# Batch 3's queries, keys and values are scaled and rounded one stage earlier

**Profile.** How to read it: one execution, slowest core, us unless ns; L and a number is a source line. 1 busy time by engine, 2 the same in 40 slices (tenths; PEclk the granted TensorE clock), 3 DMA queues, 4 the chain that set the end, 5 groups by cost and what they waited for, 6 DMA issues and landing times.

```text
span 250.3 us, 4091 instructions
## 1 busy us (share of the span) xinstructions
PE 221.2 (88%) x1383; PEld 159.3 (64%) x1383; DVE 195.3 (78%) x591; ACT 118.4 (47%) x210; POOL 94.0 (38%) x99
## 2 busy tenths in 40 slices
PE   7899997898778699898899998988988999899990
PEld 2454665643345377676656686856567999799980
DVE  5299689999799679999997999999957888552114
ACT  2443465888689740126963646456814410113100
POOL 8400047475067122522622523249651235210721
PEclk9999999999999999999999999999999999989998
DMA  5899000000000105000010050000001500006001
GB/s 150 237 347 292 18 11 14 18 3 0 0 3 16 30 4 190 0 0 0 7 38 8 18 195 21 3 1 0 3 0 24 190 22 0 3 1 230 3 0 42
DMA packets 12206, 13.38 MB, mean 53 GB/s; under 512 B 2445, under 2 KB 11418, under 8 KB 11674
## 3 DMA queue, kind: packets, MB, share of 16 engines
q1 hardware_dynamic: 12186, 13.13, 16.9%
HBM read 11.18 MB, written 1.09 MB: 49 GB/s over the span
## 4 chain that ended last, share of the span: by engine, by line
PE 62%; DVE 23%; ACT 7%; issue 6%; POOL 1%; POOLq 0%; DVEq 0%; ACTq 0%
PE MU L1259 11%; PE MG L1259 9%; DVE negm L849 6%; PE AV L1218 4%; PE MU L1272 4%; PE SA L1184 3%; PE SA L1272 3%; DVE work L788 3%; ACT wgu_expo_silu L608 3%; DVE top L783 3%; PE MG L1272 3%; PE ST L1203 3%; PE AV L1098 3%; PE AV L1289 2%; PE MG L1133 2%
## 5 line engine op out<-in xcount | busy, mean ns | idle before, releaser
L608 ACT ACTIVATE wgu_expo_silu<-ST,cexp 128x512 f32<-128x512 f32 x64 | 39.9, 684 | 10.8 <-PE ST L1203 10.7
L469 POOL TENSOR_TENSOR wd_hid<-hid,cb 128x512 f32<-128x512 f32 x20 | 25.2, 1274 | 47.3 <-DMA cb<-comb_dram 25.2
L849 DVE TENSOR_REDUCE negm<-SA 128x2 f32<-128x512 f32 x64 | 41.0, 682 | 1.9 <-PE SA L1184 1.7
L636 ACT ACTIVATE wgu_expo_silu<-MG 128x512 f32<-128x512 f32 x20 | 11.9, 597 | 51.7 <-PE MG L1259 51.7
L416 POOL TENSOR_TENSOR qs<-qs,qm 128x512 f32<-128x512 f32 x11 | 14.2, 1291 | 56.2 <-DVE qm L830 56.2
L1203 PE MATMUL ST<-qx,kmask 128*128 128x256 bf16 x128 | 22.8, 275 | 8.4 <-ACT wgu_expo_silu L608 6.6
L1184 PE MATMUL SA<-kmask,qx 128*128 128x512 bf16 x64 | 22.5, 382 | 5.1 <-DVE negm L849 4.8
L928 DVE TENSOR_TENSOR hid<-MU,wgu_expo_silu 128x512 f32<-128x512 f32 x20 | 13.8, 689 | 16.9 <-PE MU L1259 16.7
L783 DVE MAX8 top<-work 128x8 f32<-128x256 f32 x72 | 26.7, 413 | 0.0
L446 POOL TENSOR_TENSOR rstd<-vare,halfneg 128x2 f32<-128x2 f32 (+1 forms) x16 | 10.2, 638 | 44.0 <-DVE vare L873 44.0
L788 DVE MATCH_REPLACE8 work<-top,work 128x256 f32<-128x256 f32 x64 | 25.7, 409 | 0.0
(11 more groups left out here) (208 smaller groups left out, 492.8 us busy)
## 6 DMA issues: line engine op xcount, KB each, us to landing
cb<-comb_dram SPq DMA_DIRECT2D x4, 1152.0 KB, 5.8
x_sb<-in_x_dram SPq DMA_DIRECT2D x2, 512.0 KB, 4.9
wgu_expo_silu<-in_L_ffn_w_gate_dram SPq DMA_DIRECT2D x1, 1024.0 KB, 9.5
wgu_expo_silu<-in_L_ffn_w_up_dram SPq DMA_DIRECT2D x1, 1024.0 KB, 8.3
wd_hid<-in_L_ffn_w_down_dram SPq DMA_DIRECT2D x2, 512.0 KB, 5.8
out_dram<-yo SPq DMA_DIRECT2D x8, 128.0 KB, 1.8
wqkv_avT_attn<-in_L_attn_W_qkv_dram SPq DMA_DIRECT2D x1, 512.0 KB, 4.6
kmask<-k SPq DMA_DIRECT2D x32, 16.0 KB, 1.8
```

The lines of the kernel that those rows point to most:

```text
L469: pool.tensor_tensor(hid[:, 2 * f:2 * f + 2, :], hid1[:, n % RING, :, :], weight, ALU.mult).then_inc(hid_done, 1)
L608: release(act.activation(expo[:, h % ER, :, :], src[:, :].rearrange("p (t s) -> p t s", t=QT), ACT.Exp, scale=cexp[:, 0:1]), ("st", b, h))
L849: release(dve.tensor_reduce(negm[:, t, h:h + 2], src[:, :].rearrange("p (h s) -> p h s", h=2), AX.X, ALU.max, negate=True), ("s", b, i))
```

**Old kernel.**

| | before |
|---|---|
| time, median of 3 (lowest to highest) | 252.89 us (252.16 to 252.93) |
| profiled execution | 252.11 us, span 250.3 us |
| TensorE busy, matmul | 221.2 us (88%) |
| VectorE (DVE) busy | 195.3 us (78%) |
| ScalarE (ACT) busy | 118.4 us (47%) |
| GpSimd (POOL) busy | 94.0 us (38%) |
| batch 0's expert stage | 89.8 to 113.4 us |
| batch 1's score stage | 113.4 to 138.5 us |
| batch 1's expert stage | 138.5 to 161.8 us |

**Task.**

```python
def act_quant(x):
    scale = jnp.max(jnp.abs(x)) / FP8_MAX
    q = (x / scale).astype(jnp.float8_e4m3fn)
    return (q, scale)
qkv = jnp.einsum('bsh,hf->bsf', x, W_qkv)          # 16 heads of 16 channels
q8, q_scale = act_quant(q)
k8, k_scale = act_quant(k)
scores = einsum(q8, k8) * (q_scale * k_scale) / sqrt(hd)
attn = softmax(scores)
v8, v_scale = act_quant(v)
out = einsum(attn, v8) * v_scale @ W_out + b_out
x = layernorm(x + out)
# a learned adjacency: sim = QK of ctx_512, the 76 largest of each row kept, added to x, layernorm
# experts: router, top 2 of 8 experts of width 128, one shared expert of width 256
x = layernorm(x + experts(x))
```

**Change tried.** With B = 4 batches, the steps for batch 2 stay where they were. Those for batch 3 leave batch 1's score stage (loop pass b = 1) and stand in batch 0's expert stage: on ScalarE behind the silus of f = 1 (keys, queries) and f = 3 (values), on VectorE behind `hidden` of f = 1, 2 and 3, and on GpSimd behind `weigh_hidden` of f = 2, 3 and 4. The kinds are 1 for keys, 0 for queries and 2 for values. TensorE's and the DMA queue's programs are as before.

```diff
--- before.py
+++ after.py
@@ -489,9 +489,9 @@
                                        ALU.subtract).then_inc(wlow_done, 1)
 
             for b in range(B):
-                if b + 2 < B:
-                    on_grid(b + 2, 1)
-                    on_grid(b + 2, 0)
+                if b == 0:
+                    on_grid(2, 1)
+                    on_grid(2, 0)
                 if b == SPLIT:
                     full(pool, ("g", b - 1, NP2 - 1))
                     full(pool, ("u", b - 1, NP2 - 1))
@@ -505,10 +505,12 @@
                 if b > 0:
                     for t in range(QT):
                         shift_out(b - 1, t)
-                if b + 2 < B:
-                    on_grid(b + 2, 2)
+                if b == 0:
+                    on_grid(2, 2)
                 for f in range(NP2):
                     weigh_hidden(b, f)
+                    if b == 0 and f > 1:
+                        on_grid(3, (1, 0, 2)[f - 2])
                     if b + 2 == B and f == 2:
                         inv_std(0, B)
             for t in range(QT):
@@ -686,9 +688,9 @@
             for b in range(B):
                 nxt, second = b + 1 < B, b + 2 < B
 
-                if second:
-                    scale_qkv(b + 2, 1)
-                    scale_qkv(b + 2, 0)
+                if b == 0:
+                    scale_qkv(2, 1)
+                    scale_qkv(2, 0)
                 if nxt:
                     exponentials(b + 1, 0, 4)
                 if nxt:
@@ -704,8 +706,8 @@
                     exponentials(b + 1, 6, 8)
                 if nxt:
                     tanh_sim(b + 1)
-                if second:
-                    scale_qkv(b + 2, 2)
+                if b == 0:
+                    scale_qkv(2, 2)
                 if nxt:
                     weigh_sim(b + 1)
                 if b == 0:
@@ -741,6 +743,11 @@
                         for n in range(NWG * (f - 1) // (NP2 - 1), NWG * f // (NP2 - 1)):
                             high_weights(n)
                     silus(b, f)
+                    if b == 0 and f == 1:
+                        scale_qkv(3, 1)
+                        scale_qkv(3, 0)
+                    if b == 0 and f == 3:
+                        scale_qkv(3, 2)
                     if b >= 1 and f <= QT:
                         norm_out(b - 1, f - 1)
                     if b + 2 == B and f == 1:
@@ -1039,9 +1046,9 @@
                     topk_rounds(b, last_round if before else 9, ROUNDS)
                     adjacency(b)
                 last_round = cuts[2] + NP2 - 1
-                if second:
-                    rounders(b + 2, 1)
-                    rounders(b + 2, 0)
+                if b == 0:
+                    rounders(2, 1)
+                    rounders(2, 0)
                 if nxt:
                     topk_rounds(b + 1, cuts[0], cuts[1])
                     residual1(b)
@@ -1058,8 +1065,8 @@
                 router_weights(b, found)
                 if before:
                     experts_out(b - 1, 1)
-                if second:
-                    rounders(b + 2, 2)
+                if b == 0:
+                    rounders(2, 2)
                 if nxt:
                     topk_rounds(b + 1, cuts[1] + 1, cuts[2])
                 if nxt and not second:
@@ -1069,6 +1076,8 @@
                     if second:
                         row_maxima(b + 2, cuts_s[2 * f], cuts_s[2 * f + 1])
                     hidden(b, f)
+                    if b == 0 and f > 0 and f < 4:
+                        rounders(3, (1, 0, 2)[f - 1])
                     if second and f == 2:
                         split_maxima(b + 2, 0)
                     if second:
```

**Predicted.** VectorE was taken to bound batch 0's expert stage: 4.7 us of growth less 1.5 us given back, 3.2 us more; as some stalls may fall on existing waits, 255.3 us was predicted, range 252.6 to 257.6 us.

**After the run.** Change in run time: +2.1%.

The changed kernel took 258.32 us (median of nine, 256.52 to 258.85) against 252.44 us before: a ratio of 1.0212, 95% interval 1.0176 to 1.0247. The profiled execution of after took 258.09 us with a span of 256.3 us, against 252.11 and 250.3 us before.

A forecast was written before the change was run, and what follows sets the result against it.

The forecast's parts named there:

- The direction: Whole kernel: slower by over 0.3% at chance 0.78, within 0.3% at 0.12, faster by over 0.3% at 0.10.
- The stage is bound by VectorE and pays for what is added: Batch 0's expert stage: VectorE at 5.00 of 5.00 between 105 and 110 us, so added work is paid nearly in full.
- Bare work of 2.4 us: Batch 0's expert stage: three added pairs of rounders on VectorE, 0.79 us each when undisturbed, 2.4 us.
- Stalls of 0.9 us for each pair: Behind `hidden` in batch 0's expert stage: VectorE's pairs stall beside GpSimd's work, about 0.9 us each, 2.7 us.
- 0.4 us of slack: Batch 0's expert stage: VectorE's own slack, about 0.4 us, taken off the added work and stalls.
- a stage longer by 4.7 us: Batch 0's expert stage: added pairs and stalls less VectorE's slack make it grow by some 4.7 us.
- GpSimd's moved additions would add to the stalls: Batch 0's expert stage: two more GpSimd operations behind three weighings, counted within stalls of about 0.9 us for each pair.
- 0.8 us taken off the time: Whole kernel: some stalls may fall on waits that exist already, so the likeliest time was put at 255.3 us.
- 0.6 us given back in batch 1's score stage: Batch 1's score stage: two pairs removed, 2.6 us of VectorE, but TensorE waited only 0.38 us; about 0.6 us back.
- 0.9 us behind it: Start of batch 1's expert stage: the third pair leaves where VectorE and TensorE are matched; may give 0.9 us.

**Why the prediction was wrong.**

The direction was right; the time, 255.3 us with a range to 257.6, was not: the kernel took 258.32 us. The main cause of the measured slowdown is that VectorE makes batch 3's rounding constants in a stage that had no VectorE time left, at places where GpSimd is at work. Three pairs of operations that need 0.79 us each took 6.19 us, and batch 0's expert stage grew from 21.43 to 26.80 us. Two runs show it. With these pairs left out and everything else moved, the stage took 21.42 us and the kernel 250.73 us against 252.13. With the pairs in front of `hidden`, VectorE's operation whose end starts GpSimd's weighing, they hardly met GpSimd; the stage took 22.90 us and the kernel 253.99 us.

Point by point:

- The stage is bound by VectorE and pays for what is added. Right: VectorE was busy for 4.93 to 4.99 us of every 5, and TensorE waited for row maxima up to 2.20 us at a time.
- Bare work of 2.4 us. Right: three undisturbed pairs took 2.37 us when they stood in front of `hidden`.
- Stalls of 0.9 us for each pair, 2.7 us in all. Right in kind, too small: 1.90, 0.96 and 0.96 us, 3.8 in all. The prediction counted one GpSimd operation for each pair, but behind the first `hidden` two weighings stand back to back, since both were held until a DMA brought the router's weights; they ran from 99.67 to 102.34 us, and both operations of the pair waited. The extra 1.1 us could have been read from the timeline of before, where the two weighings stand as one entry of 2.50 us.
- With 0.4 us of slack taken off, a stage longer by 4.7 us. It grew by 5.37 us; 6.19 us less 5.37 us leaves a slack of 0.8 us.
- GpSimd's moved additions would add to the stalls. They cost about 1.1 us of the 5.37: with them alone put back, the stage took 25.72 us. They did not lengthen the pairs, which already waited for the weighing, but made the small operations behind the second pair (the split of the row maxima) wait.
- 0.8 us taken off the time, since some stalls might fall on waits that exist already (252.89 us, the time before as then known, plus 3.2 is 256.1, and the forecast said 255.3). Such a wait existed: the split of the maxima waited for the weighing before the change, 1.26 us for one operation. Behind the second pair it no longer met the weighing, but it waited for GpSimd's moved addition instead, 1.24 us, and no saving of this kind shows in the stage.
- 0.6 us given back in batch 1's score stage and 0.9 us behind it. Too much: 0.22 and 0.53 us. In the score stage the wait of 0.38 us for VectorE's chain ended, and VectorE then stood idle for 2.84 us before the router, where it had been idle for 1.35; TensorE is nearly full in that stage, and its waits of 0.86 and 0.32 us there are for ScalarE's exponentials, which the change leaves as they were. 2.6 us taken from VectorE there were worth a tenth of that.
- A term that was missing: TensorE's granted clock. The prediction put it at nothing and gave no reason. In the profile of after it fell to 1.2 GHz near 190 us, and TensorE's stretch from the transposes of batch 2's `x` to those of its router weights `comb` took 9.61 us, not 8.00.

The sum as it came out in the profiles: 5.37 less 0.75, plus 1.61 for the clock, less 0.2 of small differences, is 6.0 us. The first two make 4.6 us and do not hang on the clock. The forecast had 4.7 less 1.5 less 0.8 in their place, or 2.4 us. The step that failed most is the clock (1.6 us); then the 0.8 us that was taken off and the give-back (0.8 us each), and the growth of the stage (0.7 us, from 1.1 us more of stalls and 0.4 us more of slack). An estimate without the fall is 258.1 less 1.6, or 256.5 us, which lies inside the range: the forecast had the mechanism, and left the clock out.

Why the clock fell is open. One and the same kernel, the one with the pairs in front of `hidden`, showed the fall near 190 us in one profile (9.55 us) and not in another (7.99 us), so a single profile cannot put it down to the change. With nothing moved and only spare work of the same kind added, the fall was there too (9.62 us); with GpSimd's additions alone put back, the stretch took 8.00 us. But it is not shown to be mere chance either: by the mean granted clock all 12 executions of the changed kernel were at 0.985 or lower, and only 6 of 14 of the kernel before. With the spare work all four were at 0.984 to 0.986; with the additions put back three of four were at 0.990 or 0.991. The change thus seems to make a low clock more likely, by a way that no run shows, and only the profiles show where it lay. Nor does the mean clock fix the time: three of the changed kernel's 12 executions took 256.5 to 257.1 us at 0.980 to 0.985, where the others took 258.1 to 258.9 us.

On the wait itself, the Trainium skill, "SBUF — State Buffer", section "Who interferes with whom", states that VectorE and GpSimd share a pair of SBUF ports. By it a VectorE instruction contends with GpSimd for them in a two-port mode, which `tensor_scalar` and `cast` can enter, or when it has two SBUF inputs while GpSimd reads SBUF; a reduction on this chip does not; and the loser blocks for the other's whole instruction. The traces agree in these rows: an operation of 0.43 us took 1.37 us beside one of 1.38 us, a `tensor_tensor` with two SBUF inputs of 16 columns took 1.26 us beside a weighing of 1.27 us, and reductions stayed at 0.68 us each.

**What to carry to other kernels.**

Before work is moved onto a shared engine, look at what the neighbour does at that very place: the same two VectorE operations cost 0.79 us in front of the instruction that wakes GpSimd and 1.75 to 2.69 us behind it. An engine's busy share in the stage left is no measure of what leaving is worth; 2.6 us off VectorE's chain gave 0.22 us, because TensorE had waited for its end for only 0.38 us. And where a kernel has places at which the clock may fall, compare two profiles stage by stage, and the mean granted clock of all timed executions, before a difference of 1.6 us is given to the change or to chance.

**What the runs showed of the hardware.**

- A wait of VectorE for GpSimd shows as a longer instruction, not as idle time: VectorE counts as busy for 4.97 of 5 us while it completes 10 instructions instead of 13. The count and the durations by instruction give it away, the busy share does not.
- A waiting VectorE operation gets through before a second GpSimd operation that stands right behind the first is over: beside two weighings recorded from 99.67 to 102.34 us, VectorE's first operation took 1.36 us and ended at 101.22 us, and its second took 1.37 us. The two weighings took 2.67 us, against 2.50 us in the kernel before.
- VectorE operations that waited here: `tensor_scalar` on 128x512 (0.42 to 1.36 us), a cast of 16 columns (0.17 to 1.24 us) and a `tensor_tensor` of 16 columns with both inputs in SBUF (0.18 to 1.26 us).
- The granted clock fell though TensorE was never recorded idle for longer than 0.70 us between the transposes of batch 2's `x` and the fall; ahead of it stood 16 matmuls of 9 columns each. That was so in three profiles, and the same stretch passed without a fall in four others. The Trainium skill, "TensorE: Matmul & The Clock Gate", section "What's actually happening", says that a monitor of TensorE's activity switches its clock between 1.2 and 2.4 GHz, and that the number of matmuls run at the low clock at a kernel's start varies from run to run. The levels of 0.50 and 1.00 agree with it. The two profiles of one kernel (9.55 and 7.99 us for the same stretch) show such a variation in mid-kernel.
